# A graph layer and a mixture of 128 experts: another order of the last set, the sums and the output projection

## The diff under test

VectorE adds the last set directly after the third one, finishes the first three tiles, and only then makes the third pair's sums; finishes 3 and 4 stand between these and the fourth pair's sums. The bank of the plain products becomes a fourth bank, and a bias tensor that is no longer read becomes a fourth result buffer. The copies have three buffers, and TensorE turns each tile three ahead of its projection instead of one.

```diff
-        oT = sb("oT", [P, 2, K, P])
+        oT = sb("oT", [P, 3, K, P])
...
-        result = [b_rep[:, 0]..., b_rep[:, 1]..., bias_bc[:]]
+        result = [b_rep[:, 0]..., b_rep[:, 1]..., bias_bc[:], b_comb_bc[:]]
...
-        end_bank = [bank[0], bank[1], bank[2]]
+        end_bank = [bank[0], bank[1], bank[2], plain_bank]
+        ENDING = len(end_bank)
...
-                if j >= 2:
-                    act.wait_ge(o_mult, j - 1)
-                nc.scalar.activation(oT[:, j % 2, :, 0:r], halves(end_bank[j % 3], r), ACT.Copy)...
+                if j >= 3:
+                    act.wait_ge(o_mult, j - 2)
+                nc.scalar.activation(oT[:, j % 3, :, 0:r], halves(end_bank[j % ENDING], r), ACT.Copy)...
...
             for q in range(SETS):
                 add_set(q, FINAL * SETS + q, ...)
-                if q == SETS - 2:
-                    end_pair(q)
-            finish(0)
-            finish(1)
+            for j in range(3):
+                finish(j)
+            end_pair(SETS - 2)
+            finish(3)
+            finish(4)
             end_pair(SETS - 1)
-            for j in range(2, TILES):
+            for j in range(5, TILES):
                 finish(j)
...
-                if j >= 3:
-                    pe.wait_ge(result_made, j - 2)
+                if j == ENDING - 1:
+                    pe.wait_ge(plain_scaled, CHUNKS * PLAIN)
+                if j >= ENDING:
+                    pe.wait_ge(result_made, j - ENDING + 1)
...
+            for j in range(3):
+                turn_sums(j)
             for j in range(TILES):
-                turn_sums(j)
-                if j >= 1:
-                    project_out(j - 1)
-            project_out(LAST)
+                project_out(j)
+                if j + 3 < TILES:
+                    turn_sums(j + 3)
```

More of the change, by code:

```diff
@@ L153, in gnn_ffn @@
                     .rearrange("p (b c) -> p b c", b=FRONT) for h in range(2)] for q in range(SETS)]
-        result = [b_rep[:, 0].rearrange("p k c -> p (k c)"), b_rep[:, 1].rearrange("p k c -> p (k c)"), bias_bc[:]]
+        result = [b_rep[:, 0].rearrange("p k c -> p (k c)"), b_rep[:, 1].rearrange("p k c -> p (k c)"), bias_bc[:],
+                  b_comb_bc[:]]
         RESULTS = len(result)
@@ L799, in _ @@
                 act.wait_ge(o_turned, j + 1)
-                if j >= 2:
-                    act.wait_ge(o_mult, j - 1)
-                nc.scalar.activation(oT[:, j % 2, :, 0:r], halves(end_bank[j % 3], r), ACT.Copy).then_inc(oT_made, 1)
+                if j >= 3:
+                    act.wait_ge(o_mult, j - 2)
+                nc.scalar.activation(oT[:, j % 3, :, 0:r], halves(end_bank[j % ENDING], r), ACT.Copy).then_inc(oT_made, 1)
         @block.vector
@@ L1017, in finish @@
                     dve.wait_ge(stored[j % RESULTS], 16 * (j // RESULTS))
-                nc.vector.tensor_tensor(result[j % RESULTS][0:r], end_bank[j % 3][0:r, D:2 * D], x_sb[0:r, t], ALU.add)\
+                nc.vector.tensor_tensor(result[j % RESULTS][0:r], end_bank[j % ENDING][0:r, D:2 * D], x_sb[0:r, t], ALU.add)\
                   .then_inc(result_made, 1)
@@ L1270, in turn_sums @@
                     pe.wait_ge(sum_dve, j - POOL_SUMS + 1)
-                if j >= 3:
-                    pe.wait_ge(result_made, j - 2)
+                if j == ENDING - 1:
+                    pe.wait_ge(plain_scaled, CHUNKS * PLAIN)
+                if j >= ENDING:
+                    pe.wait_ge(result_made, j - ENDING + 1)
                 for k in range(K):
-                    last = nc.tensor.transpose(end_bank[j % 3][:, k * P:k * P + r], sums[k][0:r], ident[0:r, 0:r])
+                    last = nc.tensor.transpose(end_bank[j % ENDING][:, k * P:k * P + r], sums[k][0:r], ident[0:r, 0:r])
                 last.then_inc(o_turned, 1)
@@ L1280, in project_out @@
                 for k in range(K):
-                    last = nc.tensor.matmul(end_bank[j % 3][0:r, D:2 * D], oT[:, j % 2, k, 0:r], woT[:, k],
+                    last = nc.tensor.matmul(end_bank[j % ENDING][0:r, D:2 * D], oT[:, j % 3, k, 0:r], woT[:, k],
                                             start=(k == 0), stop=(k == K - 1))
                 last.then_inc(o_mult, 1)
+            for j in range(3):
+                turn_sums(j)
             for j in range(TILES):
-                turn_sums(j)
-                if j >= 1:
-                    project_out(j - 1)
-            project_out(LAST)
+                project_out(j)
+                if j + 3 < TILES:
+                    turn_sums(j + 3)
 _INS = ['x', 'adj', 'L0_gnn_W_self', 'L0_gnn_b_self', 'L0_gnn_W_nb', 'L0_gnn_b_nb', 'L0_gnn_W_comb', 'L0_gnn_b_comb',
```

## The computation

```python
x = x + gnn(layernorm(x), adj, ...)          # relu of a two-part linear layer
h = layernorm(x)
d = norm(h[:, None, :] - positions[None], axis=-1)        # 128 positions
attn = softmax(scales / (d + 0.1), axis=-1)               # (1354, 128)
o = einsum('tn,td,nde->te', attn, h, value_weight)        # value_weight (128, 256, 256)
x = x + o @ out_W.T + out_b
```

## Baseline

| What | Value |
|---|---|
| Median of 3 runs | 1039.9 us |
| Lowest and highest | 1038.94 and 1042.03 us |
| Profiled execution: its time, and its span in the trace | 1038.45 us, 1036.7 us |
| Busy share of the span: PE, DVE, POOL, ACT | 97%, 88%, 75%, 35% |
| Chain of waits: share of PE, DVE, ACT | 89%, 5%, 2% |

### Its profile

How to read it: one execution, slowest core, us unless ns; L and a number is a source line. 1 busy time by engine, 2 the same in 40 slices (tenths; PEclk the granted TensorE clock), 3 DMA queues, 4 the chain that set the end, 5 groups by cost and what they waited for, 6 DMA issues and landing times.

```text
span 1036.7 us, 20514 instructions
## 1 busy us (share of the span) xinstructions
PE 1006.6 (97%) x7183; PEld 940.5 (91%) x7183; DVE 911.0 (88%) x1282; ACT 358.8 (35%) x746; POOL 772.9 (75%) x671
## 2 busy tenths in 40 slices
PE   8988789999999999999999999999999999999996
PEld 7887689999999999999999999999999999999995
DVE  6876779999999999999999999999999999999996
ACT  3577323333323333323333323333323333323321
POOL 4534598777788777788777788777778777778763
PEclk9998899999999999999999999999999999999999
DMA  7410011011111111111011111001111101111001
GB/s 244 161 64 1 21 41 40 22 39 40 40 40 40 26 35 40 40 40 40 26 35 40 40 40 40 32 28 40 40 40 40 37 23 40 40 40 40 20 1 54
DMA packets 23572, 45.65 MB, mean 44 GB/s; under 512 B 1830, under 2 KB 5306, under 8 KB 23556
## 3 DMA queue, kind: packets, MB, share of 16 engines
q1 hardware_dynamic: 23556, 45.44, 14.1%
HBM read 44.05 MB, written 1.39 MB: 44 GB/s over the span
## 4 chain that ended last, share of the span: by engine, by line
PE 89%; DVE 5%; ACT 2%; POOL 1%; issue 1%; DMA 0%; SPq 0%; ACTq 0%; DVEq 0%; POOLq 0%
PE ps L1158 20%; PE ps L1160 20%; PE ps L1159 20%; PE ps L1140 8%; PE ps L1141 8%; PE ps L1142 8%; DVE normed L900 1%; PE ps L1281 1%; DVE attn L933 1%; PE ps L1105 1%; PE ps L1107 0%; PE ps L1106 0%; DMA x_sb<-in_x_dram 0%; DVE normed L998 0%; DVE x_sb L947 0%
## 5 line engine op out<-in xcount | busy, mean ns | idle before, releaser
L900 DVE SCALAR_TENSOR_TENSOR skip<-ps,attn_cur,skip 128x640 f32<-128x640 f32 x496 | 404.1, 877 | 37.6 <-PE ps L1160 37.6
L900 DVE SCALAR_TENSOR_TENSOR normed<-ps,attn_cur,normed 128x640 f32<-128x640 f32 x496 | 399.3, 875 | 37.8 <-PE ps L1160 37.8
L673 ACT ACTIVATE adj_sb<-ps,attn_cur 128x256 f32<-128x256 f32 x374 | 157.4, 472 | 599.4 <-PE ps L1142 590.9
L398 POOL TENSOR_TENSOR early<-early,adj_sb 128x512 f32<-128x512 f32 x189 | 232.9, 1233 | 165.9 <-ACT adj_sb L673 165.9
L1158 PE MATMUL ps<-y_hi,t_hi 128*128 128x256 f32 x896 | 253.7, 283 | 4.8 <-POOL y_lo L394 4.3
L1158 PE MATMUL ps<-v_hi,t_hi 128*128 128x256 f32 x896 | 253.5, 283 | 1.1 <-DVE skip L900 0.9
L1160 PE MATMUL ps<-y_hi,t_lo 128*128 128x256 f32 x896 | 253.1, 283 | 0.0
L1159 PE MATMUL ps<-y_lo,t_hi 128*128 128x256 f32 x896 | 252.5, 282 | 0.0
L1159 PE MATMUL ps<-v_lo,t_hi 128*128 128x256 f32 x896 | 252.3, 282 | 0.0
L1160 PE MATMUL ps<-v_hi,t_lo 128*128 128x256 f32 x896 | 251.9, 281 | 0.0
L1158 PEld LDWEIGHTS ps<-y_hi,t_hi 128*128 128x128 f32 x896 | 169.9, 190 | 10.9 <-POOL y_lo L394 4.5
(11 more groups left out here) (149 smaller groups left out, 1364.6 us busy)
## 6 DMA issues: line engine op xcount, KB each, us to landing
v_raw<-_L_ffn_value_weight_dram SPq DMA_DIRECT2D x64, 512.0 KB, 3.7
adj_sb<-in_adj_dram SPq DMA_DIRECT2D x10, 677.0 KB, 4.1
x_sb<-in_x_dram SPq DMA_DIRECT2D x2, 512.0 KB, 5.2
out_dram<-b_rep SPq DMA_DIRECT2D x7, 128.0 KB, 1.7
early<-in_L_gnn_W_comb_dram SPq DMA_DIRECT2D x2, 256.0 KB, 3.7
adj_sb<-in_adj_dram SPq DMA_DIRECT2D x1, 391.4 KB
out_dram<-bias_bc SPq DMA_DIRECT2D x3, 128.0 KB, 1.7
early<-in_L_gnn_W_self_dram SPq DMA_DIRECT2D x1, 256.0 KB, 2.8
```

Source lines behind the costliest of these rows:

```text
L398: return nc.gpsimd.tensor_tensor(plain_acc[:, t], plain_acc[:, t], scaled[t], ALU.add)
L673: last = nc.scalar.activation(to[:, e].rearrange("p (j c) -> p j c", j=2), src[:, e], ACT.Copy, scale=cols(e))
L900: return nc.vector.scalar_tensor_tensor(a, five_at(q, h, e, r), scalar(r, t, e), a, ALU.mult, ALU.add)
```

## Timing with the edit

Change in run time: -0.25%.

| What | Before | After |
|---|---|---|
| Median, 16 runs each | 1040.65 us | 1038.32 us |
| Lowest and highest | 1038.75 and 1042.54 us | 1036.61 and 1041.39 us |
| Ratio, with its 95% interval | | 0.9975 [0.9967, 0.9984] |
| Profiled execution: its time, its span | 1038.45 us, 1036.7 us | 1038.76 us, 1036.9 us |
| First projection to last finish, starts, in the trace | 15.05 us | 12.82 us |

The account below looks back on a forecast made before the run. Behind the last expert products VectorE holds back TensorE, which then sets the end at 1.08 us a tile. The last finish moves from 1032.60 to near 1030.5, 2.1 us less; forecast 1037.6 us, range 1036.0 to 1039.3.

Parts of the forecast that it names:

- The arithmetic of the new order: Behind the last expert products: tile 0 finished at 1019.5 instead of 1022.3, then TensorE goes on at 1.08 us a tile.
- projections 1 to 4: On TensorE after projection 0 at 1017.55: starts at 18.7, 19.8, 20.9 and 22.0, the fourth tile turned at 1018.5.
- 0.9 us behind the third pair's sums and 0.5 us behind the fourth pair's: Two waits left on TensorE: 0.9 us until finish 3 frees the bank for tile 7, 0.5 us before tile 9.
- the last finish 12.95 us after the first projection: End of the kernel: last finish starts near 1030.5 instead of 1032.60, a gain of 2.1 us, 0.2%.
- The part of the fourth bank: At TensorE's first tiles: the fourth bank lets the fourth tile be turned at 1018.5, ahead of projections 1 to 4.
- The price of the sums: On VectorE after tile 2's finish at 1021.3: third pair's sums priced at 1.99 us, like the fourth pair's.
- the way to no gain: Third pair's sums still cost 3.00 us, each bank's hand-over adds a few tenths: 1040.3 us; no chance of its own given.

## Looking back

### Why the prediction was right

**The main cause is that VectorE finishes the first three tiles before it makes the third pair's sums.** Before, the first finish came 4.35 us after the first projection's start, and TensorE, whose next transposes needed the bank that this finish reads, stood for 2.70 us. After the change it comes at 1.31 us, that wait is gone, and the stretch in the trace from the start of the first projection to the start of the last finish is 12.82 us instead of 15.05, 2.23 us less; the medians differ by 2.33 us. With VectorE's new order alone, on three banks, the stretch was 13.04 us and the time 0.9977 of before. With the third pair's sums put ahead of the first finishes, all else as in the change, it was 15.53 us: adding the last set first brought nothing where the sums, and not the finishes, followed it. About 1.0 of the 2.23 us, by an estimate given below, comes with a second effect of the same order: the sums now start when GpSimd has ended, and take 2.00 us instead of 3.00.

**The arithmetic of the new order held step by step.** The prediction had projections 1 to 4 start 1.15, 2.25, 3.35 and 4.45 us after the first one; they start at 1.18, 2.27, 3.35 and 4.44. It priced the third pair's sums in the new place at 1.99 us; they took 2.00. It expected TensorE to stand for 0.9 us behind the third pair's sums and 0.5 us behind the fourth pair's; by the starts it is 0.86 and 0.39. It put the last finish 12.95 us after the first projection, and it came at 12.82, so the gain was put at 2.1 us and is 2.23.

**The predicted time is 0.7 us low, mostly for its base.** It is 1037.6 us against 1038.32 us. The base was the 1039.9 us that three runs of before gave; with 16 runs the kernel before has 1040.65 us. And 1039.9 less the gain of 2.1 us is 1037.8 us: the forecast lies 0.2 us under the prediction's own sum, without a reason given. The gain itself was sized rightly.

**The part of the fourth bank was not told apart.** The prediction let the fourth bank carry TensorE through the first tiles. The traces show that three banks do nearly as well: the bank, the buffers and turning three ahead are worth 0.22 us on top of the new order, one pair of transposes that moves ahead of the first projection. Alone, under VectorE's old order, they gave a time ratio of 1.0003 [0.9994, 1.0013], and TensorE still stood for 2.69 us. A further bank didn't help while the engine that empties all of them was busy elsewhere.

**The price of the sums held, for a reason that the prediction didn't give.** It priced the third pair's sums at 1.99 us, like the fourth pair's, without saying why they should be as cheap, and it named as the way to no gain that they cost 3.00 us in the new place too, with a few tenths more at each bank. The sums do depend on GpSimd: beside its work they took 3.00 us before the change and 3.34 us when put directly behind the last set, without it 2.00 us. In the new place GpSimd has ended, 0.51 us before they start; that they would miss it was not worked out, so this step was in part luck. With 14 more additions given to GpSimd the two pairs' sums took 2.49 and 2.32 us, 0.81 us more together, and the last finish came 0.82 us later; the gain in the trace fell from 2.23 to 1.41 us. By an estimate from that, sums of 3.00 us for the third pair would have cost 1.0 us, and 1.2 us of the gain would have been left, so the way to no gain was overpriced; and no tenths came on top at the banks, where the waits were 0.86 and 0.39 us against 0.9 and 0.5 predicted.

The Trainium skill, page "SBUF — State Buffer", section "Who interferes with whom", states that a VectorE instruction with two inputs in SBUF contends with a GpSimd instruction that reads SBUF, and one with at most one such input, outside certain modes, doesn't. The traces agree: the sums, with both inputs in SBUF, go from 2.00 to 3.00 us or more beside GpSimd's additions, while the adding of a set, with one of its two tiles in PSUM, does not change. In the trace before, each of the 40 instructions of it from 984 us on took 869 to 885 ns, most of that time with GpSimd at work, and the last one took 0.87 us, nearly all of it after GpSimd had ended.

### What to carry to other kernels

When a consumer stands idle, look at what its producer does between the two steps that the consumer needs: an operation that frees a buffer is worth moving ahead of longer work whose result is wanted only later. Before more buffers are added, see who empties them; here the order was worth 2.01 us in the traces, and another bank with deeper look-ahead 0.22. Ask also what runs beside the work in its new place: the same sums took 2.00 us with GpSimd idle and 3.00 us beside it. In a gain of a quarter of a per cent, measure a stretch between two events inside the trace, since whole executions of one kernel differ by more than that.

### What the runs showed of the hardware that was not expected

After a wait of 2.69 us TensorE's granted clock fell from 1.00 to 0.50, that is from 2.4 to 1.2 GHz, for 3.40 us, with the engine already at work again for 1.00 us, in the run with the banks, the buffers and the turning ahead alone, VectorE in its old order. Transposes went from 0.38 to 0.63 us, and the stretch from the first projection to the last finish grew by about 1.3 us, an estimate from the starts in that trace. Two other runs had waits of 2.70 and 2.93 us for the same finish, before the change and with the sums put first, and their granted clock stayed at 1.00 through the wait and the projections behind it. So the clock fell behind such a wait in one trace of three. That the wait brought it about is not shown; what decides it was not settled, nor whether the change gains something by it in some executions, by taking that wait away.
